# A selective-scan and mixture-of-experts block: two input tiles by ScalarE's DMA queue, constant matmuls first, batch 0's softplus without GpSimd

### What does this kernel compute?

```python
xn = layernorm(x)                                  # x: [4, 512, 512]
x_dbl = xn @ W_xproj.T                             # 64 + 16 + 16 columns
delta_raw, Bm, Cm = split(x_dbl, [64, 80])
delta = softplus(delta_raw @ W_dt.T + b_dt)
dA  = exp(delta[..., None] * -exp(A_log))          # 16 states
dBx = (delta * xn)[..., None] * Bm[:, :, None, :]
h_t = dA_t * h_(t-1) + dBx_t ;  y_t = h_t . C_t    # a scan over the 512 rows
x1 = x + layernorm(y + xn * D_param)
x2 = layernorm(x1)
f  = scatter_add(expert(x2) * weight) + shared_expert(x2)   # top 4 of 32, a capacity each
out = x1 + layernorm(f)
```

### What does the change do?

- Tiles 1 and 3 of batch 0's x are loaded by ScalarE's DMA queue, tiles 0 and 2 by SyncE's; the small weights follow on SyncE's.
- TensorE runs seven 128x128 by 128x512 matmuls on constants (the identity and a zeroed tile of y) before its first wait for the weights.
- In batch 0's softplus, 1+s is made by ScalarE for all four tiles (two were GpSimd's, two VectorE's), the subtraction of the correction is VectorE's and no longer GpSimd's, and the steps stand in earlier slots.
- GpSimd's first product with B waits for all four tiles of delta*x, where each waited for its own.
- The statistics of x for batch 1 stand in slot 3 of the prologue instead of slot 1, those of batch 2 in slot 11 of the prologue and slot 1 of batch 0's loop, those of batch 3 in slot 3 of batch 0's loop; the roots follow. For batch 0, VectorE makes -mean and variance+eps, and GpSimd only the power and one product.

```diff
--- before.py
+++ after.py
@@ -62,6 +62,9 @@
 SUM_LAG = 7
 TURN = [0, 2, 1, 3]
 WARM = 1
+WARM_FIRST = 7
+X_STATS = {(0, 11, 0): [(2, 0), (2, 1)], (1, 1, 0): [(2, 2)], (1, 1, 2): [(2, 3)],
+           **{(1, 3, j): [(3, j)] for j in range(4)}}
 AHEAD = 6
 BIG = 1.0e6
 LEAD = 2
@@ -401,7 +404,7 @@
         @block.sync
         def _(sp):
             xv = x.rearrange("b (t p) d -> b p t d", p=P)
-            for t in range(TT):
+            for t in range(0, TT, 2):
                 sp.dma_start(xall[:, 0, t], xv[0, :, t]).then_inc(tile_loaded[t], 16)
             sp.dma_start(wx[:], wxT.rearrange("(t p) e -> p t e", p=P)).then_inc(small_loaded, 16)
             sp.dma_start(wd[:], wdT).then_inc(small_loaded, 16)
@@ -595,6 +598,9 @@
                 nc.tensor.matmul(sum_bank(tt), ident[:, :], hc[:, o % HC_RING], start=(n == 0), stop=(n == N - 1)).then_inc(hc_summed, 1)
 
             pe.wait_ge(pool_const, 2)
+            pe.wait_ge(dve_const, 2)
+            for i in range(WARM_FIRST):
+                nc.tensor.matmul(ps_sum[i % 2], ident[:, :], y[:, 1, 0, :], start=True, stop=True)
             pe.wait_ge(small_loaded, 16 * 7)
             for b, n, j, pieces in slots_of_all():
                 u = unit(b, n, j) - Y_LAG
@@ -769,14 +775,14 @@
                 for i in ([j] if n == 7 else []) if b > 0 else [j - 1] if n == 4 and j >= 1 else [3] if (n, j) == (5, 0) else []:
                     act.wait_ge(abs_ready, 4 * b + i + 1)
                     nc.scalar.activation(soft[:, i], onep[:, i], ACT.Exp, scale=-1.0).then_inc(exp_ready, 1)
-                if n == 8 and b > 0:
-                    act.wait_ge(exp_ready, 4 * b + j + 1)
-                    nc.scalar.activation(onep[:, j, :], soft[:, j], ACT.Identity, bias=1.0).then_inc(onep_ready, 1)
-                if n == 9:
-                    act.wait_ge(corr_ready, 4 * b + j + 1)
-                    if j == 0 and b > 1:
+                for i in ([j] if n == 8 else []) if b > 0 else [j - 2] if n == 4 and j >= 2 else [j + 2] if n == 5 and j < 2 else []:
+                    act.wait_ge(exp_ready, 4 * b + i + 1)
+                    nc.scalar.activation(onep[:, i, :], soft[:, i], ACT.Identity, bias=1.0).then_inc(onep_ready, 1)
+                for i in ([j] if n == 9 else []) if b > 0 else {(5, 0): [0], (5, 1): [1], (5, 2): [2], (5, 3): [3]}.get((n, j), []):
+                    act.wait_ge(corr_ready, 4 * b + i + 1)
+                    if i == 0 and b > 1:
                         nc.scalar.preload_act_table_set("natural_log_exp_and_others")
-                    nc.scalar.activation(soft[:, j], soft[:, j], ACT.Ln, bias=1.0).then_inc(ln_ready, 1)
+                    nc.scalar.activation(soft[:, i], soft[:, i], ACT.Ln, bias=1.0).then_inc(ln_ready, 1)
 
             def post(n, j, b):
 
@@ -809,6 +815,9 @@
                         act.wait_ge(shared_stored[k % 2], 16 * (k // 2))
                     take(("dn", b, i), shout[:, k % 2], ps("dn", b, i))
 
+            xv = x.rearrange("b (t p) d -> b p t d", p=P)
+            for t in range(1, TT, 2):
+                act.dma_start(xall[:, 0, t], xv[0, :, t]).then_inc(tile_loaded[t], 16)
             nc.scalar.preload_act_table_set("natural_log_exp_and_others")
             act.wait_ge(small_loaded, 16 * 7)
             nc.scalar.activation(nA[:, :, :], nA[:, :, :], ACT.Exp).then_inc(nA_exp, 1)
@@ -901,7 +910,7 @@
                     then(last)
                     for t in range(TT):
                         last = nc.vector.bn_aggr(mv[:, place, t, :], stat[:, place, t, :])
-                    if what != "x" and b == B - 1:
+                    if (b == 0 if what == "x" else b == B - 1):
                         then(last)
                         nc.vector.tensor_scalar(shift[:, place, :], mv[:, place, :, 0], -1.0, None, ALU.mult)
                         last = nc.vector.tensor_scalar(vpe[:, place, :], mv[:, place, :, 1], EPS, None, ALU.add)
@@ -937,6 +946,16 @@
                 dve.wait_ge(log1p_ready, 4 * b + i + 1)
                 nc.vector.tensor_tensor(delta[b % 2][:, i, :], delta[b % 2][:, i, :], soft[:, i], ALU.add).then_inc(delta_ready, 1)
 
+            def correct(b, i):
+                dve.wait_ge(onep_ready, 4 * b + i + 1)
+                nc.vector.scalar_tensor_tensor(out=onep[:, i], in0=onep[:, i], scalar=1.0, in1=soft[:, i],
+                                               op0=ALU.subtract, op1=ALU.subtract).then_inc(corr_ready, 1)
+
+            def subtract_first(i):
+                dve.wait_ge(corr_ready, i + 1)
+                wait_taken(dve, "draw", 0, i)
+                nc.vector.tensor_tensor(delta[0][:, i, :], delta[0][:, i, :], onep[:, i], ALU.subtract).then_inc(log1p_ready, 1)
+
             def front(n, j, b):
                 if b == 0 and n == 1 and j == 0:
                     dve.wait_ge(rstd_ready, NORM["x", 0] + 1)
@@ -944,25 +963,26 @@
                         nc.vector.tensor_scalar(nrm[:, i, :], xall[:, 0, i], rstd[:, 0, i:i + 1], shift[:, 0, i:i + 1], ALU.mult, ALU.add).then_inc(xn_ready, 1)
                 if b == 0 and n == 2 and j < 2:
                     nc.vector.tensor_copy(xnT[0][:, 2 * j + 1, :], wait_full(dve, "xnT", 0, 2 * j + 1)).then_inc(taken("xnT", 0, 2 * j + 1), 1)
-                if b == 0 and n < B:
-                    if n == 0:
-                        dve.wait_ge(tile_loaded[j], 16)
-                    elif j == 0:
-                        dve.wait_ge(x_loaded[n - 1], 16)
-                    variance("x", n, j, xall[:, n, j, :])
+                for rows, i in [(0, j)] if (b, n) == (0, 0) else [(1, j)] if (b, n) == (0, 3) else X_STATS.get((b, n, j), []):
+                    if rows == 0:
+                        dve.wait_ge(tile_loaded[i], 16)
+                    elif i == 0:
+                        dve.wait_ge(x_loaded[rows - 1], 16)
+                    variance("x", rows, i, xall[:, rows, i, :])
+                if (b, n, j) == (0, 4, 3):
+                    correct(0, 0)
+                    subtract_first(0)
                 if b == 0 and n == 4:
                     dve.wait_ge(abs_ready, j + 1)
                     nc.vector.tensor_scalar(delta[0][:, j, :], wait_full(dve, "draw", 0, j), bdt[:, j:j + 1], 0.0, ALU.add, ALU.max).then_inc(taken("draw", 0, j), 1)
-                if b == 0 and n == 8 and j >= 2:
-                    dve.wait_ge(exp_ready, j + 1)
-                    nc.vector.tensor_scalar(onep[:, j], soft[:, j], 1.0, None, ALU.add).then_inc(onep_ready, 1)
                 if (n, j) == (7, 1):
                     ps = wait_full(dve, "bc", b, 0)
                     nc.vector.tensor_copy(bct[:, b % 2].rearrange("p a e -> p (a e)"), ps[:, 0:TT * XE]).then_inc(taken("bc", b, 0), 1)
-                for i in ([j] if n == 8 else []) if b == 0 else [4 * (n - 8) + j - 1] if 1 <= 4 * (n - 8) + j <= 4 else []:
-                    dve.wait_ge(onep_ready, 4 * b + i + 1)
-                    nc.vector.scalar_tensor_tensor(out=onep[:, i], in0=onep[:, i], scalar=1.0, in1=soft[:, i],
-                                                   op0=ALU.subtract, op1=ALU.subtract).then_inc(corr_ready, 1)
+                for i in [j] if b == 0 and n == 5 and j else []:
+                    correct(b, i)
+                    subtract_first(i)
+                for i in [4 * (n - 8) + j - 1] if b > 0 and 1 <= 4 * (n - 8) + j <= 4 else []:
+                    correct(b, i)
                 if n == 9 and b == 0:
                     dve.wait_ge(ln_ready, j + 1)
                     add_delta(b, j)
@@ -1229,7 +1249,7 @@
                 s, dt = divmod(u, 4)
                 b, n = divmod(s, N)
                 if n == 0:
-                    pool.wait_ge(dxd_ready, 4 * b + dt + 1)
+                    pool.wait_ge(dxd_ready, 4 * b + dt + 1 if b else DT)
                 if dt == 0:
                     pool.wait_ge(b_spread[s % BC_RING], 16 * (s // BC_RING + 1))
                 if s >= 2:
@@ -1237,17 +1257,11 @@
                 nc.gpsimd.tensor_tensor(dbx[:, s % 2, dt, :], dxd[b % 2][:, dt, :], bcb[:, s % BC_RING], ALU.mult).then_inc(dbx_ready, 1)
 
             def front(n, j, b):
-                if b == 0 and n < 3 and j == 3:
-                    root(n, NORM["x", n])
-                if b == 0 and n == 8 and j < 2:
-                    pool.wait_ge(exp_ready, j + 1)
-                    nc.gpsimd.tensor_scalar(onep[:, j, :], soft[:, j], 1.0, None, ALU.add).then_inc(onep_ready, 1)
-                if b == 0 and n == 9:
-                    pool.wait_ge(corr_ready, j + 1)
-                    wait_taken(pool, "draw", 0, j)
-                    nc.gpsimd.tensor_tensor(delta[0][:, j, :], delta[0][:, j, :], onep[:, j], ALU.subtract).then_inc(log1p_ready, 1)
-                if (b, n, j) == (1, 9, 0):
-                    root(3, NORM["x", 3])
+                if (b, n, j) == (0, 0, 3):
+                    root_rest(0, NORM["x", 0], slice(0, TT))
+                rows = {(0, 3, 3): 1, (1, 5, 0): 2, (1, 9, 0): 3}.get((b, n, j))
```

(2 more changed lines are left out.)

### Where does the old version spend its time?

The page is one execution under the profiler, slowest core; times in us unless marked ns, Lnnn a source line. Parts: engine busy times, 40 slices in busy tenths (PEclk is TensorE's granted clock), DMA queues, the critical chain, the costliest instruction groups (busy, mean ns, idle before and its releaser), DMA issues.

```text
span 831.7 us, 10809 instructions
## 1 busy us (share of the span) xinstructions
PE 715.2 (86%) x3378; PEld 424.5 (51%) x3378; DVE 562.9 (68%) x908; ACT 442.8 (53%) x737; POOL 558.2 (67%) x506
## 2 busy tenths in 40 slices
PE   3269879789679999768997978999999999999983
PEld 2144434444335546334553534544478777877731
DVE  6987999999999988999998899957200000000046
ACT  3488978899645789844655845531022222222213
POOL 2697899899778889858979975640644444443335
PEclk9769999999989999979999999999999999999997
DMA  6455111113000021300001410018049999999497
GB/s 223 153 190 204 39 39 38 39 41 102 25 26 27 13 66 52 113 25 27 27 21 43 140 38 1 1 51 354 2 154 334 338 335 340 340 345 339 118 345 269
DMA packets 40524, 111.79 MB, mean 134 GB/s; under 512 B 7856, under 2 KB 7856, under 8 KB 36384
## 3 DMA queue, kind: packets, MB, share of 16 engines
q1 hardware_dynamic: 33312, 100.74, 34.5%
q0 software_dynamic: 7168, 10.53, 5.7%
HBM read 88.55 MB, written 22.73 MB: 134 GB/s over the span
## 4 chain that ended last, share of the span: by engine, by line
PE 57%; DVE 20%; POOL 9%; issue 7%; ACT 4%; DMA 2%; DVEq 0%; SPq 0%; POOLq 0%; ACTq 0%
PE ps_sum L638 14%; PE ps_misc L534 12%; PE ps_ht L509 8%; DVE arena L916 7%; PE ps_sum L595 6%; PE ps_ht L647 6%; POOL arena L1237 6%; DVE y L926 2%; PE ps_misc L509 2%; PE ps_ht L534 1%; PE ps_dA L534 1%; PE ps_sum L534 1%; DVE onep L964 1%; PE ps_misc L553 1%; PE ps_dA L625 1%
## 5 line engine op out<-in xcount | busy, mean ns | idle before, releaser
L916 DVE TENSOR_TENSOR_SCAN arena<-ps_dA,arena 128x512 f32<-128x512 f32 x256 | 304.2, 1212 | 23.5 <-PE ps_ht L509 10.7
L719 ACT ACTIVATE ps_dA<-arena,nA 128x512 f32<-128x512 f32 x256 | 177.2, 692 | 126.4 <-DVE arena L916 124.3
L509 PEld LDWEIGHTS ps_ht<-ident,arena 128*128 128x128 f32 x1024 | 123.4, 145 | 170.6 <-issue 107.8
L509 PE MATMUL ps_ht<-ident,arena 128*128 128x128 f32 x1024 | 162.4, 284 | 41.3 <-DVE y L926 30.5
L1237 POOL TENSOR_TENSOR arena<-xnT,arena 128x512 f32<-128x512 f32 x128 | 164.4, 1305 | 26.6 <-DVE arena L916 23.2
L1237 POOL TENSOR_TENSOR arena<-arena 128x512 f32<-128x512 f32 x128 | 160.6, 1277 | 29.8 <-DVE arena L916 29.1
L595 PE MATMUL ps_sum<-arena,ident 128*128 128x512 f32 x256 | 134.8, 609 | 0.0
L1172 DVE TENSOR_TENSOR arena<-arena,ps_sum 128x192 f32<-128x192 f32 x32 | 11.3, 355 | 172.1 <-ACT arena L839 172.1
L638 PE MATMUL ps_sum<-arena 128*128 128x96 f32 x1024 | 120.0, 276 | 0.3 <-issue 0.3
L638 PEld LDWEIGHTS ps_sum<-arena 128*128 128x128 f32 x1024 | 116.9, 192 | 0.9 <-issue 0.9
L1317 POOL DMA_INDIRECT ffn_rows<-arena,slots x32 | 45.5, 1423 | 97.6 <-ACT arena L846 97.3
(11 more groups left out here) (269 smaller groups left out, 833.7 us busy)
## 6 DMA issues: line engine op xcount, KB each, us to landing
arena<-in_wexp SPq DMA_DIRECT2D x32, 1536.0 KB, 8.8
arena<-b_rows SPq DMA_DIRECT2D x64, 256.0 KB, 3.3
ffn_rows<-y SPq DMA_DIRECT2D x4, 1024.0 KB, 5.9
x_rows<-nrm SPq DMA_DIRECT2D x4, 1024.0 KB, 6.3
arena<-ffn_rows SPq DMA_DIRECT2D x8, 512.0 KB, 10.9
out<-arena SPq DMA_DIRECT2D x8, 512.0 KB, 3.7
ffn_rows<-shout SPq DMA_DIRECT2D x14, 256.0 KB, 2.2
xall<-in_x SPq DMA_DIRECT2D x3, 1024.0 KB, 8.4
```

The costliest lines, as they stand in the source:

```text
L509: last = nc.tensor.transpose(dst[0:src(j).shape[1], j * width:j * width + k], src(j), ident[0:k, 0:k])
L719: nc.scalar.activation(ps_dA[u % DA_RING], delta[b % 2][:, dt, :], ACT.Exp, scale=nA[:, dt, n:n + 1]).then_inc(dA_ready, 1)
L916: nc.vector.tensor_tensor_scan(h[:, s % 2, dt], ps_dA[u % DA_RING], dbx[:, s % 2, dt, :], 0.0, ALU.mult, ALU.add).then_inc(h_ready, 1)
```

### What were the times without the change?

| | |
|---|---|
| time, median of 3 runs | 834.41 us (834.08 to 838.59) |
| the profiled execution | 833.55 us, span 831.7 us |
| busy: TensorE, VectorE | 715.2 us (86%), 562.9 us (68%) |
| busy: GpSimd, ScalarE | 558.2 us (67%), 442.8 us (53%) |
| mean granted TensorE clock | 0.962 of full speed |
| first scan of the main loop | starts at 42.26 us |

### Did it help?

New time over old: 0.9918, so faster.

With the change the kernel takes 828.21 us (827.24 to 829.85, 4 runs) against 835.56 us (834.08 to 838.59, 4 runs) for the kernel before. The ratio is 0.9918, with a 95% interval of 0.9896 to 0.9939: 0.8% faster. The two profiled executions took 827.24 and 833.55 us, with spans of 825.4 and 831.7 us, so 6.3 us are to be found in the traces; the medians are 7.35 us apart.

The account below looks back on a forecast made before the run. The prediction took one chain before the first scan, from loading batch 0's x through softplus, as the bound, with no engine full. Terms 1.2 + 1 + 1 + 4 - 1 gave about 6 us: 828 us, range 824.5 to 832.

Parts of the forecast that it names:

- Softplus, 4 us forecast: From x_dbl's copy to the first scan: 22.5 us would become about 18.5 with GpSimd out, a gain of 4 us.
- GpSimd's wait for all four tiles: Before the first scans: with the moved statistics, its delay could outweigh the softplus gains, ending at 836 us; slower given 0.03.
- The constant matmuls, 1 of 2 us forecast: First transposes: matmuls warm TensorE but end some 3 us before them, so 1 of 2 us is gained.
- The statistics out of the way of VectorE's copies: Ahead of x_dbl: VectorE's copies no longer queue behind batch 1's statistics, a gain of 1 us.
- The second queue and the shorter root, 1.2 us: Front of the chain: two queues issue tiles sooner, GpSimd's root loses two of four operations; about 1.2 us together.
- 1 us given back in the loop: At or near the loop: moved statistics add some 4.5 us of VectorE work, losing about 1 us.
- TensorE meets the loop at the low clock as before: Entry to the scan loop: TensorE would still be at a low clock, unchanged; no size given.

### Why was the prediction right, and which steps of it missed?

The forecast was 828 us, with the first scan some 7 us sooner and 1 us given back; the kernel took 828.21 us. That the two figures lie so close is partly luck: the forecast took 6 us off a median of 834.41 us, while the one measured beside the result was 835.56 us, so that the gain was 7.35 us; and inside the sum a softplus term too large by 0.35 us stood against a term for the transposes and copies too small by 0.3 and a loss in the loop too large by 0.3. **The main cause: the chain in front of the first scan became 7.0 us shorter (42.26 to 35.25 us), 3.65 us of it in batch 0's softplus, and 6.3 us of that are left at the end of batch 0's loop and, in the two profiled executions, at the end of the kernel.** The steps, one by one:

- *Softplus, 4 us forecast: right, slightly too large.* From the copy of x_dbl to the first scan the time fell from 22.46 to 18.81 us. With the softplus part alone, the kernel took 832.14 us against 835.97, and the stretch was 18.81 us. With the whole change but the old softplus it took 833.32 us. Of the 3.65 us some 2.35 come from taking GpSimd out of the softplus with the new slots, and some 1.3 from holding back its first product, an estimate: with the product not held back the stretch was 21.31 us, of which 1.2 were two moved statistics passes. What 1+s on ScalarE, the subtraction on VectorE and the earlier slots bring one by one was not isolated.
- *GpSimd's wait for all four tiles, counted as a cost and named as the way to a slower kernel: wrong in sign.* With each product waiting for its own tile, VectorE's products of delta and x took 1.64 us instead of 0.69, the first scan came 2.5 us later after x_dbl, and the kernel took 831.89 us. Some 1.2 us of the 2.5 are the two moved statistics passes, which then stand openly before the first scan (36.16 to 37.36 us); the rest is the slower products less the wait.
- *The constant matmuls, 1 of 2 us forecast because they would end 3 us before the transposes: too small, and the reason was wrong.* They ended at 10.5 us, 0.55 us before the transposes, as the first of them ran at the low clock (their weight loads stand 0.86 us apart up to 6.86 us and 0.43 us apart from 7.32 us on). In the other kernels that have them they ended 0.83 to 1.47 us before, and the transposes still took 1.06 or 1.07 us. Without them the way from the first transpose to x_dbl was 7.17 us instead of 5.41, and the kernel took 830.02 us: 1.8 us.
- *The statistics out of the way of VectorE's copies, 1 us forecast and added to the term before: the two don't add.* They share one stretch, which fell from 7.70 to 5.41 us, 2.3 us where 2 were forecast for both. With the statistics put back alone x_dbl came at 20.02 us against 19.80 before the change, in spite of the constant matmuls, and the kernel took 833.07 us. Whoever undoes either part undoes more than its forecast share.
- *The second queue and the shorter root, 1.2 us: right in size (1.1 us), with a loss in it that the forecast didn't have.* The statistics of x were complete 0.96 us sooner (their aggregates start at 6.87 against 7.83 us). From there to the end of GpSimd's root 2.11 us passed instead of 2.57, so the shorter root is worth 0.46 us. And 0.36 us were lost again, because ScalarE's normalisation stood behind an activation that waited for the last small weights until 9.22 us. Of the 0.96 us the second queue has only about 0.3: with all four tiles on one queue the aggregates started at 7.18 us, and with the old front and only the softplus changed at 7.20 us. In the four other executions with two queues, each of a kernel with one part of the change left out, the small weights landed sooner and the first transposes started at 10.64 to 10.78 us. The other 0.6 us of the 0.96 is the last tile of x, which landed later in the profiled execution of the kernel before than in those two.
- *1 us given back in the loop: the mechanism was right, the size 0.7.* The lead was 7.0 us at the first scan and 6.3 us when batch 0's y was closed. The five kernels with statistics in the loop lost 0.4 to 0.7 us between these points, the two without lost none.
- *TensorE meets the loop at the low clock as before: right.* Its granted clock was 0.50 from 35 to 47 us, and 1.00 from 48 to 60 us.

Undoing the parts one at a time makes more than the whole: in the time from the first transpose to the first scan they cost 1.8 (constant matmuls), 4.85 (softplus) and 3.8 us (statistics), 10.4 together, where the whole change gained 5.9 (30.16 to 24.22 us). The parts lean on each other: two of the moved statistics passes are free only while GpSimd's first product hides them, and the fast transposes only help once the copies can follow.

### What carries over to other kernels?

Where VectorE carries the critical chain with two-input operations, a GpSimd operation beside it can be paid for by VectorE (here 1.64 us instead of 0.69 for a product): try to let GpSimd's work start when the chain is past, even if its inputs are ready sooner. Before a chain is made faster at one point, look at what stands in front of the next engine's instruction in its own program; here, with the statistics put back, a faster TensorE met a copy that stood behind them, and x_dbl came at 20.02 us, no sooner than before. Work that is moved from the chain into a loop is cheap where its engine isn't the one that the loop waits for: six statistics passes of 0.67 us and two sets of aggregates of 0.38 us, 4.8 us of VectorE, cost 0.4 to 0.7 us there.

### What did the hardware show that was not expected?

- The granted clock in the rows doesn't tell the state ahead of the first record of the clock, which in the trace of the kernel without the constant matmuls stands at 14.3 us. The stretch from 10 to 14 us of the kernel without the constant matmuls reads 1.00, and in it sixteen transposes took 1.94 and 1.91 us, where they take 1.06 and 1.04 us in a warm stretch that also reads 1.00. The durations show the 1.2 GHz level: at a granted clock of 0.50, from 42 us on in the kernel after, four such transposes took 1.09 us. The view of two stretches of the kernel without the constant matmuls (busy us and instructions of PE, PEld, DVE, ACT, POOL; then granted clock, DMA share, GB/s), and then those four transposes:

```profile
10.00:14.00 4.00, 3.34 (x16) 3.37 (x17) 0.77 (x2) 1.62 (x4) 0.00 (x0) 1.00 1.05 401
14.00:18.00 4.00, 3.79 (x10) 1.34 (x8) 3.45 (x9) 2.70 (x6) 0.07 (x1) 1.00 0.49 179
```

```profile
42.22 1.09 PE L512 MATMUL ps_misc<-ident,nrm 128*128 128x128 f32 x4 [19.20 <-ACT nrm L743]
```

- Constants warm TensorE as well as data: the weight loads of the constant matmuls stand some 0.86 us apart up to 6.86 us and 0.43 us apart from 7.32 us on, the following transposes ran at the upper level. By the Trainium skill, page "TensorE: Matmul & The Clock Gate", section "What's actually happening", the clock has a cold level of 1.2 GHz and a warm one of 2.4 GHz and follows how busy the array was; the trace agrees, with weight loads 0.86 and 0.43 us apart.
- A rest of 1.90 us between the second pass and the rest of the projection, with the statistics put back, was followed by a granted clock of 0.51 from 16 to 19 us, and six passes of the projection took 4.51 us. In the whole change eight took 3.60. Rests of 0.55 to 1.47 us between the constant matmuls and the transposes left eight transposes at 1.06 or 1.07 us.
